# Splitting the attention probabilities on GpSimd instead of VectorE, with a new order of the pieces on every engine

## The chip, the cores and the metric

The kernel runs on one Trainium2 chip as one program on its eight cores. Cores do not talk to each other: each takes 384 tokens of one of four sequences (352 kept by the first core of a pair, 160 by the second, the rest is overlap). The metric is the time of one execution in device microseconds, taken on the slowest of the eight cores. The median of three runs stands for a kernel.

## The reference

```python
x = _layernorm(x + cron_root_attn(x, Wq, Wk, Wv, Wo))        # 16 query heads, 4 KV heads of 8; x is (4, 512, 128)
h = x
for i in range(6):                                           # DEPTH layers, 16 heads of 64, windows of 32
    q, k, v = split(shift_tokens(h) @ Wqkv[i])
    q = l2norm(q) * q_scale[i]; k = l2norm(k) * k_scale[i]
    q, k = rotary(q), rotary(k)                              # with a scale that depends on the position
    sim = einsum(q, keys of own and preceding window) * 8    # masked
    h = softmax(sim) @ v -> @ Wo[i] + h                      # the attention of a layer
    t = layernorm(shift_tokens(h)) * g[i] + bln[i]
    a, gate = split(t @ W1[i] + b1[i])
    h = (a * gelu(gate)) @ W2[i] + b2[i] + h                 # the feed-forward of a layer
x = _layernorm(x + h)
```

## The kernel before, in words

**Tiling.** The 384 tokens of a core are three chunks of 128. A layer's attention is cut into units: one unit is one chunk and four of the 16 heads ("a quad", two pairs of heads), so a layer has 12 units, and the six layers have 72, numbered n = 0 to 71. In the first chunk of each layer but the first, 32 of the 128 columns are left out of the rotary and projection work. The first part (the sparse attention ahead of the layers, lines 462 to 559 for TensorE) takes about the first 35 us. Then a software pipeline runs over steps: `STEPS` goes from -6 to 77, and each engine has its own list of pieces for a step, written out by hand; `unit(step, lead, piece)` runs the piece for unit step + lead, and `chunk(step, since, piece)` runs a piece of the feed-forward for chunk m when step = 4(m+1) + since, so once in four steps. Every engine works its list strictly in order and waits on semaphores.

**A unit's way through the engines.** TensorE projects keys and queries (`project`, L599; c = 1 keys, c = 0 queries), each from a high and a low bf16 part in three products. ScalarE squares them (`squared`, L887), VectorE multiplies them by the rotary tables (`products`, L1120: `sined` goes to `rsin`, `cosined` to `rsum`), SyncE exchanges lanes of `rsin` by DMA (`cross`, L423), GpSimd adds the result (`add`, L1273) and makes the low part of the squares (`lower_squares`, L1265). TensorE sums the squares (`sum_squares`, L627, L629), VectorE floors them (L1125), ScalarE makes the inverse norms with a logarithm and an exponential (`log_norms` L892, `norms` L900), GpSimd makes their low part (L1280), TensorE spreads them (`spread_norms`, L642), VectorE scales the keys (`normalise_keys`, L1132). TensorE makes the values (`values`, L612), ScalarE copies them out (`copy_values`, L921), GpSimd lowers them (`lower_values`, L1285). `project` of queries and `values` share a PSUM bank: the next projection waits until ScalarE has copied the values. TensorE makes the scores (L661, L668), VectorE finds the peak (L1142) and subtracts it (`shift`, L1148), ScalarE takes the exponentials with a sum (`exponents`, L912, eight instructions), VectorE inverts the sums (L1154) and multiplies (`divide`, L1158, into `pn`), then splits the probabilities into a high and a low bf16 part in place (`lower_probs`, L1164) and transposes them (`turn`, L1171, `pn` to `pT`). TensorE multiplies with the values in two halves (`mix`, L699), and ScalarE and VectorE each copy half of the result into `heads` (`keep_heads`, L931 and L1181).

**A chunk's feed-forward** uses `heads` of four units: `out_project` in four parts (L719, fp32), `residual` on VectorE (L1187), centring and variance on TensorE (L729, L730, L735), square, logarithm and exponential on ScalarE (L937, L942, L947), `ln_scale` and `ln_shift` on VectorE (L1192, L1199), `up` in two parts on TensorE (L743), `gates` on ScalarE (L954) between two loads of a function table (L958), `hidden` on VectorE (L1205), `down` on TensorE (L751), `next_x` on VectorE (L1216), `next_tokens` on ScalarE (L854, L856), `lower_x` on GpSimd (L1297). The feed-forward of the last two chunks runs after the last step. GpSimd also splits the next layer's weights, one pair of heads a step in eight of a layer's twelve steps (`lower_weights`, L1258); ScalarE scales the next layer's rotary tables in four of them (L850).

**SyncE's queue** has, for each unit in turn: the two lane exchanges of the unit two ahead, one or two moves of values into `v_before`, and one load of weights.

**Names the change touches:** `pn` (two buffers, `R2 = 2`), `lower_probs` (L1161 to L1164), `divide` (L1156 to L1159), `turn` (L1166 to L1171), and the four lists of pieces: TensorE from L763, ScalarE from L981, VectorE from L1223, GpSimd from L1321.

Of the kernel before, what the change touches and what calls it, by code (L numbers as in the profile page):

```python
# [16 lines left out]
U32 = mybir.dt.uint32  # L17
# [103 lines left out]
def build(nc, ins, out):  # L121
    with ExitStack() as ctx:
# [57 lines left out]
        pn = sb("pn", [P, R2, COLS])  # L180
# [270 lines left out]
        def _(pe):  # L451
# [311 lines left out]
            for step in STEPS:  # L763
                fill(step)
                first_last_norm(step, 1, z_variance)
                unit(step, -3, mix, 0)
                early_chunk(step, 4, up, 1, f_xn, f_gates)
                unit(step, 0, scores)
                chunk(step, 3, ln_centre)
                fill(step)  # L770
                unit(step, -3, mix, 1)
                unit(step, 1, spread_norms)
                early_chunk(step, 4, up, 0, f_gate, f_up)
                first_last_norm(step, 0, z_centre)
                chunk(step, 1, out_project, 0)
                norm_a(tick(step))
                chunk(step, 3, ln_var)
                unit(step, 1, values)
                chunk(step, 2, out_project, 2)
                fill(step)  # L780
                unit(step, 3, project, 1)
                unit(step, 2, sum_squares)
                chunk(step, 2, out_project, 3)
                chunk(step, 1, out_project, 1)
                early_chunk(step, 4, down)
                unit(step, 3, project, 0)
                fill(step)
            up(LAST_FF - 1, 1, f_xn, f_gates)
# [13 lines left out]
        def _(act):  # L802
# [178 lines left out]
            for step in STEPS:  # L981
                chunk(step, 5, next_tokens)
                early_chunk(step, 4, table, GELU)
                early_chunk(step, 4, gates)
                early_chunk(step, 4, table, LN_EXP)
                first_last_norm(step, 1, z_square)
                unit(step, -1, exponents)
                chunk(step, 3, ln_square)
                norm_a(tick(step))
                unit(step, -3, keep_heads)  # L990
                chunk(step, 3, ln_log)
                unit(step, 1, copy_values)
                chunk(step, 3, ln_rstd)
                unit(step, 3, squared, 1)
                next_rotary(step + 1, 4)
                first_last_norm(step, 2, z_rstds)
                unit(step, 2, log_norms)
                unit(step, 3, squared, 0)
                unit(step, 2, norms)
# [10 lines left out]
        def _(dve):  # L1010
# [145 lines left out]
            def divide(n):  # L1156
                dve.wait_ge(recips, n + 1)
                dve.tensor_tensor(by_head(pn[:, n % R2, :]), by_head(pe_[:, n % R3, :]),  # L1158
                                  PS[:, B_S, SUMS].unsqueeze(2).to_broadcast([P, 4, 2 * WIN]), ALU.mult).then_inc(normed, 1)  # L1159

            def lower_probs(n):  # L1161
                dve.wait_ge(normed, n + 1)
                words = pn[:, n % R2, :]
                dve.tensor_tensor(part(words, LOW), words, part(words, HIGH), ALU.subtract).then_inc(probs, 1)  # L1164

            def turn(n):  # L1166
# [4 lines left out]
                dve.transpose(pT[:, n % R3, :].bitcast(U32), pn[:, n % R2, :].bitcast(U32)).then_inc(turned, 1)  # L1171
# [51 lines left out]
            for step in STEPS:  # L1223
                unit(step, -1, invert_sums)
                norm_a(tick(step))
                unit(step, 0, shift)
                unit(step, 2, floor_squares)
                chunk(step, 3, ln_scale)
                chunk(step, 3, ln_shift)
                unit(step, -1, divide)  # L1230
                early_chunk(step, 4, next_x)
                unit(step, 3, products, 1, 1)
                chunk(step, 2, residual)
                unit(step, -1, lower_probs)
                unit(step, 3, products, 0, 1)
# [159 lines left out]
```

## Time and profile before

| | us |
|---|---|
| median of 3 runs | 426.95 (426.37 to 430.14) |
| profiled execution, its own time | 418.71 |
| its span on the slowest core (core 6) | 416.9 |
| spans of the eight cores | 412.7 to 416.9 |

The profile is of one execution; its time of 418.71 lies 1.8 above its span and 8.24 below the median of the runs shown. PE is TensorE's matmuls, PEld its weight loads, DVE is VectorE, ACT ScalarE, POOL GpSimd, SP SyncE. A timeline row gives start, duration, engine, line, operation, tiles, shape and count, and in brackets the idle time before it and what ended it. A row of the chain of waits gives start, length and the engine and line that held the end up. In a table of stretches each row has the length, then each engine's busy time (and its instructions), the granted share of TensorE's clock, the share of the DMA engines and GB/s. Busy times of consecutive instructions overlap a little, so the distance from start to start says more than the duration.

### The profile page before, as it was taken

To read this page: it belongs to the slowest core of one execution; us is meant where nothing else is said; L and a number is where in the kernel's file an instruction comes from. 1 tells how busy PE (TensorE), PEld (TensorE's weight loads), DVE (VectorE), ACT (ScalarE), POOL (GpSimd) and SP (SyncE) were. 2 spreads that over 40 slices of the span, in tenths; PEclk is the share of its full clock that TensorE was granted. 3 is DMA by queue.
4 is the path that set the end of the run, shared out by engine and by line. 5 is a ranking of instruction groups with operands and counts; after the bars stand their busy time and mean duration, and the time that the engine had idled before them with its cause. 6 is when DMAs were issued, how large, how long until landed. Compare 5 with 4: busy or idle time off the path is not lost.

```text
span 416.9 us, 23259 instructions; the slowest of 8 cores (412.7 to 416.9 us)
## 1 busy us (share of the span) xinstructions
PE 383.0 (92%) x8769; PEld 314.0 (75%) x8785; DVE 358.3 (86%) x1151; ACT 325.5 (78%) x1278; POOL 290.2 (70%) x513
## 2 busy tenths in 40 slices
PE   7877889999999999999999999999899899999896
PEld 3665656888788787878787888878787778787674
DVE  5875599999999998999998999999899889999713
ACT  3574487788889989798879898898989697978525
POOL 0475879878678886689785878967797857686200
PEclk9998999999999999999999999999999999999969
DMA  7800254544543444434344534444433433232000
GB/s 198 265 2 27 84 141 132 135 115 132 147 129 108 129 139 133 142 106 140 112 141 119 142 106 148 124 123 141 132 120 119 130 105 100 67 103 76 22 2 19
DMA packets 36108, 47.46 MB, mean 114 GB/s; under 512 B 6688, under 2 KB 24992, under 8 KB 36000
## 3 DMA queue, kind: packets, MB, share of 16 engines
q1 hardware_dynamic: 35424, 45.64, 36.8%
q8 instruction: 72, 1.18, 1.4%
q14 instruction: 36, 0.29, 0.3%
q10 hardware_dynamic: 576, 0.35, 0.3%
HBM read 18.24 MB, written 0.20 MB: 44 GB/s over the span
## 4 chain that ended last, share of the span: by engine, by line
PE 59%; ACT 24%; issue 6%; DVE 4%; DMA 2%; SPq 2%; POOL 1%; ACTq 0%; DVEq 0%; POOLq 0%
PE PS L699 12%; ACT L958 10%; PE PS L719 10%; PE PS L599 10%; ACT pe L912 5%; PE PS L668 5%; PE PS L612 4%; PE PS L642 4%; ACT gate L954 3%; PE PS L661 3%; PE PS L455 2%; DMA crossed<-rsin 2%; PE PS L729 2%; PE PS L735 2%; PE PS L627 1%
## 5 line engine op out<-in xcount | busy, mean ns | idle before, releaser
L1265 POOL TENSOR_TENSOR sq_lo<-sq 128x256 bf16<-128x256 f32 (+1 forms) x144 | 88.2, 613 | 51.1 <-ACT sq L887 51.1
L1273 POOL TENSOR_TENSOR rsum<-rsum,crossed 128x256 f32<-128x256 f32 (+1 forms) x144 | 99.8, 693 | 11.3 <-DMA crossed<-rsin 11.0
L912 ACT ACTIVATE pe<-sh,rn 128x64 f32<-128x64 f32 x288 | 96.2, 336 | 1.5 <-DVE sh L1148 0.9
L599 PE MATMUL PS<-xs,w_qkv 128*128 128x128 bf16 (+1 forms) x864 | 71.0, 216 | 9.4 <-ACT v_own L921 7.7
L887 ACT ACTIVATE sq<-PS 128x256 f32<-128x256 f32 (+1 forms) x144 | 52.6, 365 | 23.3 <-PE PS L599 21.9
L599 PEld LDWEIGHTS PS<-xs,w_qkv 128*128 128x128 bf16 x864 | 57.5, 99 | 16.7 <-issue 11.8
L699 PE MATMUL PS<-pT,v_before 32*128 32x64 bf16 x1584 | 64.6, 191 | 1.1 <-DVE pT L1171 0.6
L699 PE MATMUL PS<-pT,v_own 32*128 32x64 bf16 x1584 | 63.1, 189 | 0.1
L1120 DVE TENSOR_TENSOR rsin<-PS,rot 128x256 f32<-128x256 f32 (+1 forms) x144 | 57.1, 397 | 4.8 <-ACT sq L887 4.0
L699 PEld LDWEIGHTS PS<-pT,v_before 32*128 32x128 bf16 x1584 | 43.3, 94 | 17.8 <-issue 3.2
L1120 DVE TENSOR_TENSOR rsum<-PS,rot 128x256 f32<-128x256 f32 (+1 forms) x144 | 56.5, 393 | 0.0
L912 ACT ACTIVATION_READ_ACCUMULATOR pe<-sh,rn 128x1 f32 x288 | 54.2, 188 | 0.0
L719 PE MATMUL PS<-heads,wo 128*128 128x128 f32 (+1 forms) x288 | 49.4, 297 | 0.6 <-issue 0.6
L699 PEld LDWEIGHTS PS<-pT,v_own 32*128 32x128 bf16 x1584 | 45.4, 93 | 0.2 <-issue 0.2
L1285 POOL TENSOR_TENSOR v_own<-v_own 128x256 bf16<-128x256 f32 x72 | 44.6, 620 | 0.2 <-ACT v_own L921 0.2
L958 ACT ACT_TABLE_LOAD x34 | 43.6, 1283 | 0.6
L719 PEld LDWEIGHTS PS<-heads,wo 128*128 128x128 f32 x288 | 39.3, 198 | 2.6 <-issue 0.4
L1258 POOL TENSOR_TENSOR w_qkv<-w_qkv 128x384 bf16<-128x384 f32 x48 | 41.2, 862 | 0.0
L1164 DVE TENSOR_TENSOR pn<-pn 128x256 bf16<-128x256 f32 x72 | 41.0, 570 | 0.1
L1181 DVE TENSOR_SCALAR heads<-PS 64x64 f32<-64x64 f32 (+1 forms) x96 | 31.0, 343 | 9.7 <-PE PS L699 7.8
L921 ACT ACTIVATE v_own<-PS 128x256 f32<-128x256 f32 x72 | 27.3, 379 | 11.9 <-PE PS L612 11.0
L612 PE MATMUL PS<-w_qkv,xs 128*128 128x256 bf16 x216 | 36.5, 277 | 0.0
(129 smaller groups left out, 892.8 us busy)
## 6 DMA issues: line engine op xcount, KB each, us to landing
crossed<-rsin SPq DMA_DIRECT2D x144, 128.0 KB, 2.7
w_qkv<-in_w_qkv SPq DMA_DIRECT2D x48, 192.0 KB, 3.4
v_before<-v_own SPq DMA_DIRECT2D x72, 96.0 KB, 2.1
w<-in_w SPq DMA_DIRECT2D x18, 192.0 KB, 2.9
wo<-in_wo SPq DMA_DIRECT2D x12, 256.0 KB, 3.2
v_before<-v_own SPq DMA_DIRECT2D x48, 32.0 KB, 1.9
rot<-in_rot SPq DMA_DIRECT2D x1, 768.0 KB, 6.4
wq_a_sb<-in_wq_a ACTq DMA_DIRECT2D x1, 256.0 KB, 4.2
```

Of the source, the lines that this page charges most:

```text
L599: last = pe.matmul(PS[:, B_PROJ + c, j * P + u:(j + 1) * P], part(w_qkv[:, l % 2, 2 * qd + j, c * P:(c + 1) * P], a), part(xs[:, tokens(s) ...
L612: last = pe.matmul(PS[:, B_PROJ, 0:COLS], part(xs[:, tokens(s)], a), v_words[:, :, :, b], start=(i == 0), stop=(i == 2))
L699: last = pe.matmul(out[:, g, j, half], v[side][k, j * P:(j + 1) * P, a], p[k, j, side, b], start=(side == 0 and i == 0), stop=(side == 1 a ...
L719: last = pe.matmul(PS[:, f_bank(m), columns(s, F_MIX)], wo[:, l % 2, hp, :], heads[:, hp, rest(s)], start=(hp == 0), stop=(hp == PAIRS - 1))
L887: act.activation(pairs_of(sq[:, n % R3, c, :])[:, :, u:], pairs_of(PS[:, B_PROJ + c, 0:COLS])[:, :, u:], ACT.Square).then_inc(squares[c], 1)
L912: last = act.activation(pe_[:, n % R3, cols], sh[:, n % R3, cols], ACT.Exp, scale=rn[:, n % R4, 2 * j + h:2 * j + h + 1], accum_out=total[ ...
L958: act.preload_act_table_set(name)
L1120: dve.tensor_tensor(pairs_of(out[:, n % R4, c, :])[:, :, u:], pairs_of(PS[:, B_PROJ + c, 0:COLS])[:, :, u:], table, ALU.mult).then_inc((co ...
L1258: pool.tensor_tensor(part(words, LOW), words, part(words, HIGH), ALU.subtract).then_inc(w_split, 1)
L1265: pool.tensor_tensor(pairs_of(sq_lo[:, n % R3, c, :])[:, :, u:], pairs_of(words)[:, :, u:], pairs_of(part(words, HIGH))[:, :, u:], ALU.sub ...
L1273: pool.tensor_tensor(pairs_of(rsum[:, n % R4, c, :])[:, :, u:], pairs_of(rsum[:, n % R4, c, :])[:, :, u:], pairs_of(crossed[:, n % R4, c, ...
L1285: pool.tensor_tensor(part(words, LOW), words, part(words, HIGH), ALU.subtract).then_inc(v_parts, 1)
```

## The change

`lower_probs` moves from VectorE's list to GpSimd's, with the same operation on the same operands, and `pn` gets a third buffer; `divide` then also waits for the transposition three units back. The lists of pieces of all four compute engines are written anew. SyncE's queue, the prologue ahead of the steps and the pieces after the last step stay.

```diff
-        pn = sb("pn", [P, R2, COLS])
+        pn = sb("pn", [P, R3, COLS])
...
@@ tensor: for step in STEPS
-                fill(step)
-                first_last_norm(step, 1, z_variance)
-                unit(step, -3, mix, 0)
-                early_chunk(step, 4, up, 1, f_xn, f_gates)
-                unit(step, 0, scores)
-                chunk(step, 3, ln_centre)
-                fill(step)
-                unit(step, -3, mix, 1)
-                unit(step, 1, spread_norms)
-                early_chunk(step, 4, up, 0, f_gate, f_up)
-                first_last_norm(step, 0, z_centre)
-                chunk(step, 1, out_project, 0)
+                unit(step, 1, values)
                 norm_a(tick(step))
-                chunk(step, 3, ln_var)
-                unit(step, 1, values)
-                chunk(step, 2, out_project, 2)
+                chunk(step, 2, out_project, 3)
                 fill(step)
                 unit(step, 3, project, 1)
+                fill(step)
+                early_chunk(step, 4, down)
+                chunk(step, 1, out_project, 1)
                 unit(step, 2, sum_squares)
-                chunk(step, 2, out_project, 3)
-                chunk(step, 1, out_project, 1)
-                early_chunk(step, 4, down)
                 unit(step, 3, project, 0)
+                chunk(step, 2, ln_centre)
+                chunk(step, 0, out_project, 0)
+                first_last_norm(step, 0, z_centre)
                 fill(step)
+                fill(step)
+                unit(step, -2, mix, 0)
+                chunk(step, 1, out_project, 2)
+                chunk(step, 2, ln_var)
+                early_chunk(step, 3, up, 1, f_xn, f_gates)
+                unit(step, 1, scores)
+                unit(step, -2, mix, 1)
+                early_chunk(step, 3, up, 0, f_gate, f_up)
+                first_last_norm(step, 1, z_variance)
+                unit(step, 2, spread_norms)
@@ scalar: for step in STEPS
-                chunk(step, 5, next_tokens)
+                unit(step, 1, norms)
                 early_chunk(step, 4, table, GELU)
                 early_chunk(step, 4, gates)
                 early_chunk(step, 4, table, LN_EXP)
+                chunk(step, 3, ln_square)
+                unit(step, -1, exponents)
+                chunk(step, 3, ln_log)
+                chunk(step, 3, ln_rstd)
                 first_last_norm(step, 1, z_square)
-                unit(step, -1, exponents)
-                chunk(step, 3, ln_square)
+                unit(step, -3, keep_heads)
+                unit(step, 1, copy_values)
+                first_last_norm(step, 2, z_rstds)
+                next_rotary(step, 4)
+                unit(step, 3, squared, 1)
                 norm_a(tick(step))
-                unit(step, -3, keep_heads)
-                chunk(step, 3, ln_log)
-                unit(step, 1, copy_values)
-                chunk(step, 3, ln_rstd)
-                unit(step, 3, squared, 1)
-                next_rotary(step + 1, 4)
-                first_last_norm(step, 2, z_rstds)
+                chunk(step, 4, next_tokens)
                 unit(step, 2, log_norms)
                 unit(step, 3, squared, 0)
-                unit(step, 2, norms)
@@ vector: divide, turn
+                if n >= R3:
+                    dve.wait_ge(turned, n - R3 + 1)
-                dve.tensor_tensor(by_head(pn[:, n % R2, :]), by_head(pe_[:, n % R3, :]),
+                dve.tensor_tensor(by_head(pn[:, n % R3, :]), by_head(pe_[:, n % R3, :]),
...
@@ vector: for step in STEPS
-                unit(step, -1, invert_sums)
+                unit(step, 3, products, 1, 1)
+                unit(step, 3, products, 0, 1)
+                first_last_norm(step, 3, z_scale)
+                unit(step, 3, products, 0, 0)
+                unit(step, -1, turn)
                 norm_a(tick(step))
-                unit(step, 0, shift)
-                unit(step, 2, floor_squares)
-                chunk(step, 3, ln_scale)
-                chunk(step, 3, ln_shift)
-                unit(step, -1, divide)
-                early_chunk(step, 4, next_x)
-                unit(step, 3, products, 1, 1)
-                chunk(step, 2, residual)
-                unit(step, -1, lower_probs)
-                unit(step, 3, products, 0, 1)
-                unit(step, 3, products, 0, 0)
                 unit(step, 1, find_peaks)
-                unit(step, 3, products, 1, 0)
+                early_chunk(step, 3, hidden)
                 unit(step, -2, keep_heads)
                 unit(step, 2, normalise_keys)
-                early_chunk(step, 3, hidden)
-                first_last_norm(step, 3, z_scale)
-                unit(step, -1, turn)
+                unit(step, 0, invert_sums)
+                chunk(step, 1, residual)
+                unit(step, 0, divide)
+                early_chunk(step, 3, next_x)
+                unit(step, 3, floor_squares)
+                chunk(step, 2, ln_scale)
+                chunk(step, 2, ln_shift)
+                unit(step, 1, shift)
+                unit(step, 4, products, 1, 0)
@@ gpsimd
+            def lower_probs(n):
+                pool.wait_ge(normed, n + 1)
+                words = pn[:, n % R3, :]
+                pool.tensor_tensor(part(words, LOW), words, part(words, HIGH), ALU.subtract).then_inc(probs, 1)
...
@@ gpsimd: for step in STEPS
-                unit(step, 2, lower_squares, 0)
-                chunk(step, 5, next_tokens)
                 unit(step, 0, lower_values)
                 unit(step, 1, add, 0)
+                first_norm(tick(step), 6, lower_x)
+                unit(step, -1, lower_probs)
+                unit(step, 3, lower_squares, 1)
+                chunk(step, 4, next_tokens)
+                unit(step, 2, lower_norms)
+                unit(step, 2, add, 1)
+                unit(step, 3, lower_squares, 0)
                 next_weights(step - 2, 1)
                 chunk(step, 3, z_add)
-                unit(step, 3, lower_squares, 1)
-                first_norm(tick(step), 6, lower_x)
-                unit(step, 2, lower_norms)
-                unit(step, 2, add, 1)
```

## Rows read from the trace of the kernel before

**Rows 1.** The page: busy time of each engine, and the chain that ended last.
```profile
PE 383.0 (92%) x8769; PEld 314.0 (75%) x8785; DVE 358.3 (86%) x1151; ACT 325.5 (78%) x1278; POOL 290.2 (70%) x513
PE 59%; ACT 24%; issue 6%; DVE 4%; DMA 2%; SPq 2%; POOL 1%; ACTq 0%; DVEq 0%; POOLq 0%
```
**Rows 2.** Four stretches, each from one projection of queries to the next; PE, PEld, DVE, ACT, POOL.
```profile
184.10:188.38 4.28, 4.28 (x109) 3.69 (x110) 4.22 (x16) 4.22 (x20) 3.73 (x8) 1.00 0.35 94
188.38:192.78 4.40, 4.39 (x111) 3.61 (x110) 4.26 (x15) 3.45 (x17) 4.40 (x8) 1.00 0.53 156
192.78:197.08 4.30, 4.26 (x121) 3.56 (x121) 4.24 (x13) 3.57 (x18) 4.30 (x8) 1.00 0.48 143
197.08:203.66 6.58, 5.83 (x132) 4.99 (x133) 6.09 (x21) 6.38 (x21) 4.73 (x8) 1.00 0.46 139
```
**Rows 3.** The chain of waits in the last of these stretches.
```profile
198.13 1.28 ACT L958
...
199.67 0.57 ACT gate L954 x2
...
200.25 1.28 ACT L958
...
201.80 1.18 ACT pe L912 x7
```
**Rows 4.** Groups of instructions by line and shape: mean duration, idle time before.
```profile
L1285 POOL TENSOR_TENSOR v_own<-v_own 128x256 bf16<-128x256 f32 x72 | 44.6, 620 | 0.2 <-ACT v_own L921 0.2
...
L1164 DVE TENSOR_TENSOR pn<-pn 128x256 bf16<-128x256 f32 x72 | 41.0, 570 | 0.1
```
**Rows 5.** Line 1164 by itself: shortest, median and longest duration in ns.
```profile
L1164 DVE TENSOR_TENSOR pn<-pn x72: 428/455/1008, 52.9 to 394.8; 128x256 bf16<-128x256 f32 x72
```
**Rows 6.** GpSimd's timeline over a step with a weight split.
```profile
188.30 0.83 POOL L1258 TENSOR_TENSOR w_qkv<-w_qkv 128x384 bf16<-128x384 f32 x1
189.08 0.80 POOL L1265 TENSOR_TENSOR sq_lo<-sq 128x256 bf16<-128x256 f32 x1
...
190.68 0.61 POOL L1265 TENSOR_TENSOR sq_lo<-sq 128x256 bf16<-128x256 f32 x1
191.25 0.62 POOL L1285 TENSOR_TENSOR v_own<-v_own 128x256 bf16<-128x256 f32 x1
...
192.51 0.83 POOL L1258 TENSOR_TENSOR w_qkv<-w_qkv 128x384 bf16<-128x384 f32 x1
```
**Rows 7.** GpSimd's timeline near the start of the layers.
```profile
59.53 0.73 POOL L1273 TENSOR_TENSOR rsum<-rsum,crossed 128x256 f32<-128x256 f32 x1 [1.57 <-DMA crossed<-rsin]
```
**Rows 8.** The chain of waits at the end of the layers.
```profile
390.83 0.45 DVE pT L1171
...
391.38 0.43 DVE sh L1148
...
393.75 0.50 PE PS L761 x2
...
394.25 0.84 PE PS L699 x21
...
395.96 2.00 PE PS L719 x8
...
399.14 0.54 PE PS L455
...
400.44 1.15 PE PS L719 x4
```
**Rows 9.** Two stretches of the end, columns as in rows 2.
```profile
392.50:394.00 1.50, 0.64 (x4) 0.45 (x4) 1.40 (x4) 1.20 (x8) 0.00 (x0) 1.00 0.00 0
394.00:396.00 2.00, 1.93 (x51) 1.48 (x50) 1.14 (x4) 0.00 (x0) 0.00 (x0) 0.52 0.00 0
```
**Rows 10.** VectorE's timeline at the end: copy of the last heads, last residual sum.
```profile
400.48 0.43 DVE L1181 TENSOR_SCALAR heads<-PS 64x256 f32<-64x256 f32 x1 [3.57 <-PE PS L699]
402.91 0.29 DVE L1187 TENSOR_TENSOR xm<-PS,x 128x128 f32<-128x128 f32 x1 [2.00 <-PE PS L719]
```

More of the change, by code:

```diff
@@ L1157, in divide @@
                 dve.wait_ge(recips, n + 1)
-                dve.tensor_tensor(by_head(pn[:, n % R2, :]), by_head(pe_[:, n % R3, :]),
+                if n >= R3:
+                    dve.wait_ge(turned, n - R3 + 1)
+                dve.tensor_tensor(by_head(pn[:, n % R3, :]), by_head(pe_[:, n % R3, :]),
                                   PS[:, B_S, SUMS].unsqueeze(2).to_broadcast([P, 4, 2 * WIN]), ALU.mult).then_inc(normed, 1)
[L1161 to L1164, printed above, removed]
             def turn(n):
@@ L1170, in turn @@
                     dve.wait_ge(mixed, n - R3 + 1)
-                dve.transpose(pT[:, n % R3, :].bitcast(U32), pn[:, n % R2, :].bitcast(U32)).then_inc(turned, 1)
+                dve.transpose(pT[:, n % R3, :].bitcast(U32), pn[:, n % R3, :].bitcast(U32)).then_inc(turned, 1)
             def keep_heads(n):
```

## The prediction

> **What bounds the kernel now.** I read the page first. TensorE is busy for 383.0 us of 416.9 and VectorE for 358.3, and the chain that ended last lies on TensorE for 59%, on ScalarE for 24% and on VectorE for 4% [rows 1]. The reader is to see that VectorE is nearly as full as TensorE and yet almost never the last to arrive. A mean over the span does not tell stages apart, so the second view is a table of stretches. I cut the steady part at each projection of queries, which gives one stretch per step, and four of them make a chunk [rows 2]. Three are light (4.28, 4.40 and 4.30 us), and TensorE is busy in all or nearly all of each: 4.28, 4.39 and 4.26. The fourth is 6.58 long; there TensorE is busy for 5.83 and ScalarE for 6.38. The chain of waits inside it shows why [rows 3]: a table load of 1.28, the gates, a second table load of 1.28, then eight exponential instructions, and behind these the copies of heads and values that the next projection of queries waits for. So a chunk lasts 4.28 + 4.40 + 4.30 + 6.58 = 19.56 us: 12.98 at TensorE's pace and 6.58 at ScalarE's. There are 15 such chunks behind layer 0. The third view is GpSimd's share of the same stretches: 3.73, 4.40, 4.30 and 4.73, and in the second and third it does not rest at all [rows 2]. This engine gets the new work.
>
> **The change part by part.** *VectorE loses the split.* 72 instructions of 570 ns mean are 41.0 us [rows 4]. They spread from 428 to 1008 ns with a median of 455 [rows 5], so some are held up by something else. Beside the chain's 4% on VectorE this removal is worth little by itself: in a light stretch TensorE is still full behind it, and in the long one ScalarE is. If every light stretch came down to the shortest of the three, a chunk would gain 0.12 + 0.02, and 15 chunks 2.1 us. That is the bound on the good side; on the other side the removal can cost nothing. I take 0.5 of gain, because the chain seldom stands on VectorE.
>
> The Trainium skill says in "GPSIMD Engine Reference", section 8 (Key points), that GpSimd shares its SBUF interfaces with VectorE, and that VectorE instructions with two SBUF inputs contend with it. The split has both inputs in SBUF, so its spread in [rows 5] agrees, and by that rule both engines would lose their longest instructions. The sum above does not use this.
>
> *GpSimd gains it.* The price is known from a row of the same shape and types on the same engine: 620 ns [rows 4], and 0.57 from start to start when packed (190.68 to 191.25, [rows 6]). A step with a weight split runs from 188.30 to 192.51, 4.21 us without a pause [rows 6]. With 0.57 more it takes 4.78 at most. If the lengthening of line 1265 beside the split goes too (0.80 at 189.08 against 0.61 at 190.68, [rows 6]) it takes 4.59. Over a chunk GpSimd's work is 3.73 + 4.40 + 4.30 + 4.73 = 17.16; with 4 x 0.57 it is 19.44, or 18.68 less 4 x 0.19. Both are under 19.56, the upper one only just. In the three light stretches it then needs 13.8 to 14.3 where TensorE needs 12.98, and falls 0.8 to 1.4 behind. In the long stretch it rested 6.58 - 4.73 = 1.85, less the new 0.57 that is 1.28. So the lag is caught up once a chunk at the lower price, not quite at the upper. I take the lower, since the instruction beside which line 1265 is long is the one that leaves VectorE: cost 0. The high end of 0.1 a chunk (1.4 - 1.28) is 2 us, and more if the lag reaches a consumer in between, which is a rival below.
>
> *The added waits.* On GpSimd the split waits for `divide`. Behind it stand the low squares of the keys, the low norms, the second addition, the low squares of the queries and the weight split. In a long stretch `divide` follows the exponentials (201.80 + 1.18, [rows 3]) by about 0.6 (an instruction of the size of `shift`, 0.43 in [rows 8], and a reciprocal), which is when the squares of the next keys come in anyway. Their consumer, `sum_squares`, is a step later. Cost 0; if that cover went it would be up to 0.6 in each of 17 long stretches, 10 us. The transposition waits for GpSimd now instead of for VectorE's own order; it has moved ahead of the peak, behind three products, about 2 us after `divide`, so 0.62 fits. `divide`'s new wait for a transposition three units back is long met.
>
> *The order of units.* Written as a cycle, TensorE's list for units is the same as before, as the step only begins at another place; likewise ScalarE's. So the long stretch keeps its chain of table loads, gates, exponentials and copies: 0. The pieces of the feed-forward move by up to half a step, but none of them goes from a light stretch into the long one, where TensorE has 0.75 to spare: 0. `next_tokens` on ScalarE moves ahead of the squares of queries in the long stretch; it delays these, whose first consumer on TensorE is half a step off: 0. SyncE's queue keeps its order; the exchanges leave when VectorE has made the second `sined` product, which stands earlier now, and the value moves wait for GpSimd, which holds SyncE at most by the lag above.
>
> *The start.* GpSimd paces the first units, but there it also waited 1.57 for a lane exchange [rows 7], a gap as long as two and a half splits. I take 0.5 of gain, with 1 either way.
>
> *The end.* Here the order matters, since no new units hide a wait. Before, `mix` of unit 70 starts at 394.25, the first two parts of the last output projection take 2.00 at 395.96, `mix` of unit 71 follows with a filler of 0.54 between its halves, then come the other two parts, and the last residual sum starts at 402.91: 8.66 in all [rows 8, 10]. After the change the first part runs ahead of `mix` of unit 70 (-1.00, half of 2.00), and the filler no longer parts the halves (-0.54); the third part does. That exposes the copy of the last heads, 0.43 [rows 10], with its semaphores 0.5. `z_variance` (0.50 at 393.75) moves behind, but `shift` of unit 71 (391.38) now stands behind two VectorE instructions of the feed-forward, and `mix` of unit 70 waits for a copy behind unit 71's exponentials, so nothing is gained there. Sum: -1.0. All this ran at a granted clock of 0.52, the lower level of 1.2 GHz, after a stretch in which TensorE was busy for 0.64 of 1.50 [rows 9]. If the clock stayed at 2.4 GHz, the 6.5 us of TensorE work in it would halve, another -3. I take the middle, -2.5, with ends -1 and -4.
>
> The sum is -0.5 - 0.5 - 2.5 = -3.5 on the profiled execution's own 418.71: 415.2. The median of the runs lies 8.24 above that time, and I keep this distance: 423.5 us. A measurement of this kernel can tell about 1%, 4.3 us, from no change.
>
> **The rivals.** *First: GpSimd becomes the bound, and the kernel gets slower.* Place: light steps with a weight split, six in a layer, in five layers. Price: 4.78 instead of 12.98 / 3 = 4.33, so 0.45 x 30 = 13.5; less 2.5 at the end, +11: 438. It decides once the lag reaches TensorE inside a chunk, at its score or sum pieces. For it: GpSimd is already full in two stretches of four. Against it: the sum of 18.68 is under 19.56.
>
> The Trainium skill, "GPSIMD Engine Reference", section 4.1 (Engine selection), tells one to keep elementwise work with two inputs on VectorE, GpSimd being about twice as slow. By its 1.96 on the shortest split, 428 ns, my estimate is 0.84 a split and about 20.5 a chunk, over the 19.56, which leads to this rival; the row of 620 ns for the same shape does not bear that factor out.
>
> *Second: VectorE's fullness is the true bound.* It is busy for 4.22 of 4.28 and 6.09 of 6.58 [rows 2], and its late products and key scalings may set when TensorE starts without showing in the chain. Then a chunk could fall to TensorE's own busy sum, 4.28 + 4.39 + 4.26 + 5.83 = 18.76, 0.8 less, 12 over 15 chunks, and with the end 14.5: 412.5. Against it: the chain's 4%, and the long stretch, where ScalarE does not get shorter.
>
> *Third: nothing comes of it.* The split only changes its engine, and the end loses by exposed copies what it gains by order: 427.
>
> **How the numbers follow.** The forecast has 0.50; its own range from the bounds (-2.1 - 1 - 4 to 0 + 1 + 2 - 1, some more for order effects at each junction) is 419.5 to 429. Second rival 0.23, first 0.17, third 0.10. The range of 412 to 434 leaves out a third of the second rival and most of the first, 0.2 together. Faster by over 1% (under 422.7): nearly all of the second rival and 0.4 of the forecast, 0.42. Slower by over 1% (over 431.2): most of the first rival, 0.16. Within 1%: 0.42.
>
> **What would show it.** Right: VectorE's busy time near 317, GpSimd's near 335, `lower_probs` at about 0.62 on GpSimd, the long stretch still 6.5 to 6.9 with ScalarE full, light stretches within 0.1 of before, and some 2.5 less from `mix` of unit 70 to the last residual sum. Wrong towards the first rival: light stretches of 4.6 and more where weights are split, with TensorE waiting for lines of GpSimd. Wrong towards the second: light stretches clearly under 4.28 or long ones under 6.5. If the long stretch became shorter, my reading of ScalarE's chain would be wrong.

## The result, and the profile after

The median of 21 runs is 431.5 us (427.89 to 434.59), that of 21 runs of the kernel before 430.09 (422.28 to 434.45). The ratio of the fast runs alone is given as 1.0243, with a 95% interval of 1.016 to 1.0326, and in a repeat of the same kernel as 0.9916 (0.9773 to 1.0059): in nearly every run of either kernel some cores are granted about 0.91 of TensorE's clock over the span and the others 0.97 to 0.99, so the slowest core tells mostly of that. From here on I compare the mean span of the cores above 0.965, with its standard error. In the repeat (after_again), on one chip, the kernel before takes 414.9 +- 0.3 us by it and the changed one 417.4 +- 0.3: slower by 2.5 +- 0.4 us, 0.6%. The 21 runs of the result itself give 419.4 +- 0.3 for the changed kernel and no spans by core for the kernel before, so the loss may be larger. The forecast was 3.5 us faster.

The rows of after are of core 7 of its profiled execution (its own time 427.89, span of this core 419.2, granted clock 0.975). The page, busy times and chain, to be set beside [rows 1]:

```profile
PE 390.6 (93%) x8785; PEld 315.4 (75%) x8785; DVE 335.8 (80%) x1079; ACT 327.4 (78%) x1278; POOL 323.6 (77%) x585
...
PE 65%; ACT 19%; issue 7%; DVE 5%; DMA 2%; POOL 1%; SPq 1%; ACTq 0%; DVEq 0%; POOLq 0%
```

VectorE lost 22.5 us, GpSimd gained 33.4, and TensorE, whose work is the same, is busy for 7.6 us more, part of it at the lower clock. The chain has more of TensorE in it and hardly any GpSimd (1%, as before). The four stretches that answer to [rows 2], same columns:

```profile
182.89:187.47 4.58, 4.51 (x110) 3.78 (x111) 4.21 (x15) 4.46 (x20) 4.34 (x8) 1.00 0.33 104
187.47:191.76 4.29, 4.29 (x110) 3.61 (x110) 3.87 (x14) 3.29 (x17) 4.29 (x9) 1.00 0.36 111
191.76:196.05 4.29, 4.29 (x125) 3.54 (x122) 4.07 (x13) 4.03 (x18) 4.29 (x8) 1.00 0.45 140
196.05:202.63 6.58, 5.86 (x132) 4.95 (x132) 5.30 (x19) 6.52 (x21) 5.94 (x11) 1.00 0.37 117
sum 19.74, PE 18.94 PEld 15.88 DVE 17.45 ACT 18.30 POOL 18.86; mean PE 4.74 PEld 3.97 DVE 4.36 ACT 4.57 POOL 4.72
```

The reader is to see that the long stretch is the same to the hundredth, 6.58. Of the light ones the first is 0.30 longer, where ScalarE is now busy for 4.46, and the other two are 0.12 shorter in sum, which makes the chunk's 0.18 us more. This is one chunk on one core: in the medians over the cores in the third layer the three long stretches take 6.51, 6.93 and 6.58 before and 6.52, 6.65 and 6.57 in after_again, so one of the three got shorter. GpSimd's sum is 18.86, forecast 18.68. Its timeline over a step with a weight split, beside [rows 6], and its split by itself (shortest, median, longest in ns), beside [rows 4, 5]:

```profile
188.17 0.62 POOL L1281 TENSOR_TENSOR pn<-pn 128x256 bf16<-128x256 f32 x1
188.74 0.62 POOL L1261 TENSOR_TENSOR sq_lo<-sq 128x256 bf16<-128x256 f32 x1
...
192.76 0.62 POOL L1281 TENSOR_TENSOR pn<-pn 128x256 bf16<-128x256 f32 x1
```
```profile
L1281 POOL TENSOR_TENSOR pn<-pn x72: 607/617/633, 52.0 to 397.7; 128x256 bf16<-128x256 f32 x72
```

From one split to the next the step takes 4.59 us, which is the lower value worked out. The end, with VectorE's row of the last residual sum below it, beside [rows 8, 10], and two stretches of it, beside [rows 9]:

```profile
395.11 0.42 DVE sh L1148
...
396.99 0.28 ACT heads L931
397.26 0.24 issue
397.50 0.63 PE PS L699 x24
...
399.00 1.15 PE PS L719 x4
...
403.54 1.08 PE PS L719 x4
```
```profile
404.66 0.29 DVE L1184 TENSOR_TENSOR xm<-PS,x 128x128 f32<-128x128 f32 x1 [1.38 <-PE PS L719]
```
```profile
395.90:397.50 1.60, 0.43 (x4) 0.27 (x4) 0.87 (x3) 1.51 (x10) 0.00 (x0) 1.00 0.00 0
397.50:405.50 8.00, 7.94 (x114) 6.41 (x115) 1.75 (x5) 1.43 (x4) 1.06 (x2) 0.52 0.01 2
```

From `mix` of unit 70 (397.50) to the last residual sum (404.66) are 7.16 us, against 8.66 [rows 8, 10], at the same granted 0.52. So the order saved 1.50 there, and the clock fell to its lower level (1.2 GHz) again, behind a stretch in which TensorE was busy for 0.43 of 1.60.

### The profile page after: what moved, and what is told of

Its sections match the earlier page's. It is cut to its first block, busy times and chain, and to the rows that moved or that the text cites. A ratio compares the mean times of both kernels' runs of the same rounds, so it can differ in the third digit from the quotient of the medians.

```text
span 426.1 us, 23345 instructions; the slowest of 8 cores (419.2 to 426.1 us)
## 1 busy us (share of the span) xinstructions
PE 401.2 (94%) x8785; PEld 325.0 (76%) x8785; DVE 336.7 (79%) x1079; ACT 327.5 (77%) x1278; POOL 323.9 (76%) x585
## 4 chain that ended last, share of the span: by engine, by line
PE 67%; ACT 16%; issue 6%; POOL 4%; DVE 3%; DMA 2%; SPq 2%; ACTq 0%; POOLq 0%; DVEq 0%
PE PS L599 11%; PE PS L699 11%; PE PS L719 9%; ACT L958 7%; PE PS L612 6%; PE PS L455 5%; PE PS L668 5%; PE PS L642 4%; PE PS L743 3%; ACT gate L954 2%; DMA crossed<-rsin 2%; ACT pe L912 2%; PE PS L751 2%; PE PS L661 2%; PE PS L627 2%
## 5 line engine op out<-in xcount | busy, mean ns | idle before, releaser
L1261 POOL TENSOR_TENSOR sq_lo<-sq 128x256 bf16<-128x256 f32 (+1 forms) x144 | 84.4, 586 | 5.3 <-ACT sq L887 5.2
L1281 POOL TENSOR_TENSOR pn<-pn 128x256 bf16<-128x256 f32 x72 | 44.5, 619 | 47.3 <-DVE pn L1160 47.1
L599 PE MATMUL PS<-xs,w_qkv 128*128 128x128 bf16 (+1 forms) x864 | 73.8, 222 | 4.4 <-ACT v_own L921 1.7
L699 PE MATMUL PS<-pT,v_before 32*128 32x64 bf16 x1584 | 65.8, 193 | 2.2 <-ACT heads L931 2.1
L699 PE MATMUL PS<-pT,v_own 32*128 32x64 bf16 x1584 | 64.4, 192 | 0.0
L1120 DVE TENSOR_TENSOR rsin<-PS,rot 128x256 f32<-128x256 f32 (+1 forms) x144 | 53.1, 399 | 3.2 <-ACT sq L887 2.5
L719 PE MATMUL PS<-heads,wo 128*128 128x128 f32 (+1 forms) x288 | 52.1, 307 | 1.1 <-issue 1.1
L699 PEld LDWEIGHTS PS<-pT,v_own 32*128 32x128 bf16 x1584 | 46.4, 95 | 0.0
L719 PEld LDWEIGHTS PS<-heads,wo 128*128 128x128 f32 x288 | 40.6, 204 | 5.9 <-issue 2.8
L612 PE MATMUL PS<-w_qkv,xs 128*128 128x256 bf16 x216 | 38.4, 288 | 0.2 <-issue 0.2
L931 ACT ACTIVATE heads<-PS 64x64 f32<-64x64 f32 (+1 forms) x96 | 26.5, 301 | 15.2 <-PE PS L699 14.7
```

Source lines behind the costliest of these rows:

```text
L599: last = pe.matmul(PS[:, B_PROJ + c, j * P + u:(j + 1) * P], part(w_qkv[:, l % 2, 2 * qd + j, c * P:(c + 1) * P], a), part(xs[:, tokens(s) ...
L612: last = pe.matmul(PS[:, B_PROJ, 0:COLS], part(xs[:, tokens(s)], a), v_words[:, :, :, b], start=(i == 0), stop=(i == 2))
L699: last = pe.matmul(out[:, g, j, half], v[side][k, j * P:(j + 1) * P, a], p[k, j, side, b], start=(side == 0 and i == 0), stop=(side == 1 a ...
L719: last = pe.matmul(PS[:, f_bank(m), columns(s, F_MIX)], wo[:, l % 2, hp, :], heads[:, hp, rest(s)], start=(hp == 0), stop=(hp == PAIRS - 1))
L1120: dve.tensor_tensor(pairs_of(out[:, n % R4, c, :])[:, :, u:], pairs_of(PS[:, B_PROJ + c, 0:COLS])[:, :, u:], table, ALU.mult).then_inc((co ...
L1261: pool.tensor_tensor(pairs_of(sq_lo[:, n % R3, c, :])[:, :, u:], pairs_of(words)[:, :, u:], pairs_of(part(words, HIGH))[:, :, u:], ALU.sub ...
```

## The experiments

All are told by the mean span as above; "layer" is the shortest distance over the eight cores from the score of unit 35 to that of unit 47 in the profile (three chunks), and "end" runs from the first score product of unit 71 to the end of the span, lowest and highest core. The standard errors take the cores of a set as independent, and the sets come from four chips.

| run | span, us | layer | end | median of runs |
|---|---|---|---|---|
| kernel before (four sets) | 414.9, 414.9, 414.7, 415.1 | 57.99 | 25.7 to 28.3 | 427.8 to 428.4 |
| after_again | 417.4 +- 0.3 | 58.37 | 26.3 to 27.1 | 429.4 |
| e1_split_back | 423.8 +- 0.3 | 59.47 | 26.8 to 27.2 | 433.5 |
| e2_split_alone | 417.2 +- 0.6 | 58.72 | 25.6 to 28.3 | 430.5 |
| e5_pe_act_order | 458.2 +- 0.2 | 65.57 | 26.5 to 27.0 | 469.9 |
| f4_split_alone_late | 418.3 +- 0.3 | 58.82 | 25.6 to 28.3 | 430.6 |
| f5_after_split_late | 431.4 +- 0.2 | 60.94 | 26.8 to 27.5 | 439.8 |
| g3_before_none | 415.0 +- 0.5 | 57.89 | 25.6 to 28.4 | 428.8 |
| g4_after_none | 416.8 +- 0.3 | 58.34 | 26.3 to 27.1 | 428.0 |
| f3_end_fill | 417.6 +- 0.4 | 58.35 | 27.0 | 427.3 |
| g1_fill_two | 414.6 +- 0.3 | 58.33 | 23.6 | 424.9 |
| g2_before_fill | 412.4 +- 0.3 | 57.97 | 25.0 | 426.4 |
| f1_up_behind_norms | 417.3 +- 0.3 | 58.26 | 26.6 to 27.2 | 430.1 |
| h1_tokens_back | 413.7 +- 0.4 | 58.26 | 23.6 | 424.2 |
| h2_out_back | 421.5 +- 0.3 | 59.67 | 23.1 | 433.0 |
| h3_before_out_moved | 426.3 +- 0.3 | 60.38 | 25.8 | 437.8 |
| h4_before_end_moved | 413.4 +- 0.4 | 57.97 | 25.8 | 426.9 |

The column "layer" stands for one layer of six. The five distances between the scores of units 11, 23, 35, 47, 59 and 71, each the shortest over the cores, sum to 290.0 us before and 291.3 in after_again; the fourth of them got shorter (59.25 to 58.74), the fifth grew most (56.72 to 57.55).

**The split and the orders, taken apart.** The first question was which half of the change costs: by theory 'order' the new order of the pieces, by theory 'GpSimd' the split's new place. after_again is the changed kernel itself.

> The changed kernel once more, as a mark for the other runs. Both theories: 0.5 to 1.0% slower than before, that is some 418 us of span on cores with a granted clock above 0.965, where the profile of before has 413 to 417.

e1_split_back, the new orders with the split on VectorE:

```
+ (VectorE)  unit(step, 3, products, 1, 1)
+            unit(step, -1, lower_probs)
- (GpSimd)   unit(step, -1, lower_probs)
```

> All orders of the changed kernel and its three buffers, but the split runs on VectorE again, behind the first product. Theory 'order' (the new order of the pieces costs about 3 us, the split's place nothing): no faster than the changed kernel, spans of 417 to 420 us on cores with a granted clock above 0.965. Theory 'GpSimd' (the split makes GpSimd late, and that costs the 3 us): back to the kernel before, spans of 413 to 416.

e2_split_alone, the old orders with the split on GpSimd and three buffers:

```
- (VectorE)  unit(step, -1, lower_probs)
+ (GpSimd)   unit(step, -1, lower_probs)
             unit(step, 3, lower_squares, 1)
```

> All orders of the kernel before; only the split moves to GpSimd, behind the first addition, with three buffers. Theory 'order': within 1 us of before, spans of 413 to 416 us on cores with a granted clock above 0.965. Theory 'GpSimd': 2 to 4 us slower, spans of 417 to 420.

e5_pe_act_order, the two step lists of TensorE and ScalarE exchanged whole in the kernel before:

> The kernel before with the changed kernel's order on TensorE and ScalarE alone; VectorE, GpSimd and the split stay as before. Theory 'order', with the cost on these two engines: spans of 417 to 420 us on cores with a granted clock above 0.965, and an end from the last projection of queries no shorter than the 33 to 36 us of before. If the cost lies in VectorE's new order, or theory 'GpSimd' holds: 413 to 416.

Neither theory holds. The split alone costs 2.3 us, the new orders alone 8.9 (with the split on VectorE at this one place), and both together 2.5; within the new orders moving the split to GpSimd is worth 6.3. The orders of the engines belong together: two of them without the others cost 43 us. What e2 lost is seen in part in TensorE's waits (us in total, times, longest), first of before on core 3, then of e2 on core 5:

```profile
PE PS L599 <- ACT v_own L921: 8.0, 16, 0.7
PE PS L751 <- DVE hid L1205: 2.3, 11, 0.3
```
```profile
PE PS L599 <- ACT v_own L921: 7.7, 15, 0.7
...
PE PS L642 <- POOL rn_lo L1276: 1.4, 6, 0.3
...
PE PS L751 <- DVE hid L1202: 0.9, 5, 0.2
```

In e2 TensorE waits six times for GpSimd's low parts of the norms, where before has one such wait of 0.4; over the span its waits for VectorE's `hid` shrink by 1.4. In the one layer of the table, 0.7 us longer in e2, two waits for the low norms take 0.4. That is TensorE late by GpSimd, as in the first rival, at another piece and a smaller price.

**Is it the wait at the split, or the load?** In e2 GpSimd's longest rest by far is at the split, behind the division: 56.9 us in all.

```profile
L1281 POOL TENSOR_TENSOR pn<-pn 128x256 bf16<-128x256 f32 x72 | 44.5, 619 | 56.9 <-DVE pn L1160 56.9
```

f4 moves the split to the end of GpSimd's step in the old orders; f5 does the like in the new ones:

```
(f4, GpSimd)  unit(step, 3, lower_squares, 1)
              first_norm(tick(step), 6, lower_x)
              unit(step, 2, lower_norms)
              unit(step, 2, add, 1)
+             unit(step, -1, lower_probs)
(f5, GpSimd)  unit(step, 2, lower_norms)
+             unit(step, -1, lower_probs)
(f5, VectorE) unit(step, 1, find_peaks)
+             unit(step, -1, turn)
```

> All orders of the kernel before, the split on GpSimd as in e2_split_alone, but at the end of GpSimd's step, three instructions later. In e2 GpSimd rested 14.8 us over 24 units, all of it at the split, which waits for the division, while its result is needed some 2 us later. Theory 'blocked queue' (what e2 lost is the work that stands behind that wait): the loss of 2.3 us goes, spans of 413 to 415.5 us on cores with a granted clock above 0.965. Theory 'full' (GpSimd's sum with the split is the cost, wherever it stands): 416.5 to 418.5 as in e2.

> The changed kernel with the split behind the low squares of the keys and the low norms on GpSimd, and the transposition behind the peak on VectorE. Theory 'blocked queue': the 11.4 us that GpSimd rests at the split in 24 units become useful, 1 to 3 us less than the changed kernel's 417.4 on cores with a granted clock above 0.965. If the changed kernel loses its time on TensorE and at its two ends alone: within 0.7 us of 417.4.

The theory of the blocked queue fell: in f4 that rest is down to 4.0 us and f4 is no faster than e2, and f5 is 14 us slower than the changed kernel. Nor is it the split's own result that comes late: in e2 and in f4 the transposition, which needs it, waits for GpSimd 0.3 us in all. TensorE's waits in f5 (core 6) name the keys, which VectorE now scales behind the later transposition; that this is the whole cause was not tried by itself.

```profile
PE PS L627 <- DVE keys L1132: 7.2, 19, 0.6
```

g3 and g4 leave the split out altogether: the division writes the upper halves and the lower parts stay zero, so the lower part's product with the values is one with zeros. The transposition then waits for the division itself.

```
- dve.tensor_tensor(by_head(pn[:, n % R3, :]), ...)
+ dve.tensor_tensor(by_head(part(pn[:, n % R3, :], HIGH)), ...)
- unit(step, -1, lower_probs)
```

> The kernel before without the split on any engine: the division writes the upper parts only, the lower parts stay zero. What VectorE's relief is worth, with no load on GpSimd. Theory 'GpSimd's load' (what e2_split_alone lost is GpSimd's 0.57 us a unit): spans of 412.5 to 415 us on cores with a granted clock above 0.965. Rival 'VectorE's timing' (that VectorE runs ahead and its instructions fall beside others is itself the loss): 416.5 to 418.5, as in e2 and f4.

> The changed kernel without the split on any engine, in the same way. Theory 'GpSimd's load': 1.5 to 3 us less than the changed kernel's 417.4 on cores with a granted clock above 0.965. If what the changed kernel loses lies in TensorE's new order of pieces: 416.7 to 418.

g3 is the kernel before to 0.3 +- 0.5 us, so VectorE's relief is worth nothing that can be told, and what e2 and f4 lose beside their own runs of before (2.3 and 3.4) comes with the split's work on GpSimd. How it reaches TensorE is shown for e2 in part; f4's new waits, in front of a projection, have no releaser in the profile. The third buffer was not tried alone. g4 gains 0.6 +- 0.4 on the changed kernel, which is not clear of noise: in the new orders the load costs little, and some 2 us of its loss have nothing to do with the split.

**The clock at the end.** `keep_clock(B_NORM, 4)` issues four filler products of zeros on TensorE.

```
(f3)      + if step >= UNITS - 1: keep_clock(B_NORM, 4)
(g1)      + if step in (UNITS - 1, UNITS): keep_clock(B_NORM, 4)
            unit(step, -2, mix, 0)
(g2, before) + if step in (UNITS, UNITS + 1): keep_clock(B_NORM, 4)
            unit(step, -3, mix, 0)
```

> The changed kernel with four filler products ahead of the first half of the mix in each step from that of unit 69 on, where TensorE waits for the copy of heads. Theory 'clock' (the waits at the end let the granted clock fall to its lower level for some 10 us): the end, 26.3 to 27.0 us from the last score on, gets 2 to 4 us shorter. Rival: the clock falls all the same and the fillers stand in the way, 0 to 2 us longer.

> The changed kernel with four filler products ahead of the first half of the mix in the steps of units 69 and 70 alone. In f3_end_fill the stretch from the mix of unit 70 to the last centring took 5.94 us against 8.17, but sixteen more fillers stood on the path behind it. Theory 'clock': the end from the last score on takes 24 to 25.5 us instead of 26.9, and spans fall to 414.5 to 416 us on cores with a granted clock above 0.965. Rival (the gain of f3 was paid back by waits, not by its own fillers): 26.3 us or more, spans of 417 to 418.

> The kernel before with the same four fillers ahead of the mix of units 69 and 70. Before, the end from the last score on takes 25.7 us on cores where the clock is at its lower level shortly and 28.3 where it is long. Theory 'clock': 24.5 to 26 us on all cores, spans of 413 to 414 us instead of 414.9 on cores with a granted clock above 0.965. Rival: the fillers stand in the way, no core under 25.7.

f3 kept the clock up and gained nothing, as its fillers in the later steps stood on the path (from its chain of waits):

```profile
403.23 3.45 PE PS L455 x16
```

g1 has fillers in two steps alone, and its end is 23.6 on every core, 3.2 us shorter than the mean of 26.8. The granted clock from the last score to the end is 0.79 to 0.93 before, 0.74 to 0.81 in after_again and 0.96 to 1.00 in g1. Two stretches of g1, core 3, columns as in [rows 2]:

```profile
389.00:393.00 4.00, 3.94 (x118) 2.85 (x119) 3.10 (x10) 2.50 (x14) 1.32 (x3) 1.00 0.11 29
393.00:403.00 10.00, 9.21 (x137) 6.30 (x137) 3.32 (x10) 4.71 (x16) 1.07 (x2) 1.00 0.01 2
```

TensorE has hardly a pause and the granted clock stays at 1.00, 2.4 GHz, through both. With the clock up in both, the new order ends 1.4 us sooner (23.6 against 25.0).

**The order of the pieces.** f1 and h1 each put one piece back where it was, h2 three; h3 puts the changed kernel's places into the kernel before (h1 and h2 on top of g1, h3 and h4 on g2).

```
(f1, TensorE) unit(step, 2, spread_norms)
+             early_chunk(step, 3, up, 0, f_gate, f_up)
(h1, ScalarE)
+             chunk(step, 5, next_tokens)
              unit(step, 1, norms)
              ...
-             chunk(step, 4, next_tokens)
(h2, TensorE) unit(step, 2, sum_squares)
+             chunk(step, 0, out_project, 0)
+             chunk(step, 1, out_project, 1)
              ...
              unit(step, 2, spread_norms)
+             chunk(step, 1, out_project, 2)
(h3, TensorE)
+             chunk(step, 1, out_project, 0)
              unit(step, -3, mix, 0)
+             chunk(step, 2, out_project, 2)
              ...
              unit(step, 1, values)
+             chunk(step, 2, out_project, 3)
              ...
+             chunk(step, 1, out_project, 1)
              unit(step, 2, sum_squares)
(h4)          as h3, if step >= UNITS
```

> The changed kernel with the first half of the feed-forward's first product behind the spread norms on TensorE, as before the change, not ahead of them. Theory 'neighbours' (TensorE's pieces cost more beside their new neighbours and the product waits for the gates): 0.1 to 0.3 us less per chunk, 2 to 4 us less than 417.4 on cores with a granted clock above 0.965. Without it: within 0.7 us of 417.4.

> g1_fill_two with one edit: on ScalarE the next tokens of the feed-forward stand behind the squares of queries again, as before the change. Theory 'next tokens' (0.64 us of ScalarE ahead of the squares in the long stretch cost steady time): layers of 58.0 to 58.2 us between scores instead of 58.4, 1 to 2 us less than g1's 414.6 on cores with a granted clock above 0.965. Theory 'neighbours' (TensorE's output projection, values and first product cost more where they stand now): within 0.7 us of 414.6.

> g1_fill_two with the parts 0, 1 and 2 of the output projection at neighbours like those before the change: 0 and 1 between the sums of squares and a projection of queries, 2 between the spread norms and the values. Theory 'neighbours': these 96 products take 13.2 us in six chunks after the change and 12.1 before; they go to 12.2 to 12.6, and layers to 58.0 to 58.2 us, 1 to 3 us less than 414.6 on cores with a granted clock above 0.965. Theory 'next tokens' or 'waits elsewhere': the products get shorter but waits grow by as much, within 0.7 us of 414.6.

> The other way round: g2_before_fill with the four parts of the output projection where the changed kernel has them, all else as before. Theory 'neighbours': the 96 products take some 13 us in six chunks, layers go from 58.0 to 58.3 or more, the end from the last score on from 24.95 to 24 or less. Rival: layers stay at 58.0.

> g2_before_fill with the four parts of the output projection at the changed kernel's places in the last chunk alone. The new order at the end is worth 24.95 - 23.56 = 1.4 us by g1 and g2: an end of 23.4 to 24.2 us from the last score on, spans of 410.8 to 411.8 us on cores with a granted clock above 0.965, against 412.4 and the 414.8 of before. Rival (the gain at the end needs the new orders on the other engines too): no less than 24.7.

f1 changes nothing. h1 gains 0.9 +- 0.5 on g1 (1.4 when each is set against its own runs of before), at the edge of noise by the spans; the stretches show it more clearly. Its first stretch on core 2, beside the 4.58 above, and ScalarE's timeline in it, first of after, then of h1:

```profile
183.29:187.54 4.25, 4.25 (x109) 3.67 (x110) 4.11 (x14) 4.14 (x20) 3.88 (x8) 1.00 0.36 116
```
```profile
183.41 0.31 ACT L854 ACTIVATE xs<-x 64x128 f32<-64x128 f32 x1
183.73 0.31 ACT L856 ACTIVATE xs<-x 64x128 f32<-64x128 f32 x1
184.06 0.21 ACT L892 ACTIVATE lognorm_sb<-sumsq_sb 128x8 f32<-128x8 f32 x1
184.18 0.37 ACT L887 ACTIVATE sq<-PS 128x256 f32<-128x256 f32 x1
```
```profile
183.82 0.21 ACT L894 ACTIVATE lognorm_sb<-sumsq_sb 128x8 f32<-128x8 f32 x1
183.92 0.37 ACT L889 ACTIVATE sq<-PS 128x256 f32<-128x256 f32 x1
184.18 0.31 ACT L856 ACTIVATE xs<-x 64x128 f32<-64x128 f32 x1
```

The two halves of the next tokens no longer stand ahead of the norms' logarithm and the squares, and the stretch is 0.33 shorter. By medians over the cores that is so in one chunk of a layer (4.50 to 4.24); in the other two the stretch does not change.

h2 and h3 cost 6.9 and 13.9 us against their bases. One layer in before (core 3), after_again (core 5) and h2 (core 2), columns as in [rows 2]:

```profile
209.94:267.93 57.99, 55.33 (x1401) 47.09 (x1397) 54.48 (x182) 50.81 (x208) 46.05 (x84) 1.00 0.41 129
```
```profile
211.94:270.45 58.51, 56.15 (x1399) 46.96 (x1396) 51.08 (x170) 51.18 (x207) 51.60 (x96) 1.00 0.42 128
```
```profile
215.51:275.27 59.76, 55.69 (x1399) 46.94 (x1397) 51.04 (x170) 51.17 (x207) 51.71 (x96) 1.00 0.41 126
```

With the same products TensorE is busy for 0.82 us more in a layer after the change, and rests 0.30 less (2.36 against 2.66). h2 takes back 0.46 of the busy time, and the rests grow to 4.07. The 96 products of six chunks' output projection take 12.1 us before and 13.2 in after_again, from their start to that of the next piece, 12.0 in h2 and 12.9 in h3. TensorE's waits in h2 and in h3 (core 1) show who is late now:

```profile
PE PS L719 <- DVE x L1215: 8.1, 14, 0.6
PE PS L743 <- ACT gate L956: 6.4, 15, 0.5
PE PS L627 <- DVE keys L1134: 4.6, 12, 0.6
```
```profile
PE PS L719 <- DVE heads L1183: 4.1, 17, 0.6
```

So the neighbours of a piece do cost TensorE time, as expected, but in h2 the place that is cheaper for TensorE is dearer by what it waits for on VectorE. The waits shown for h3 are 4.1 of its 13.9; the rest was not traced. h4 misses too: the new order of the last chunk without the other engines' orders ends at 25.8, later than g2.

The experiments point to versions that beat both kernels: g2 is 2.2 +- 0.4 us under the kernel before in the mean span (0.5%), h4 1.8 +- 0.5 and h1 1.4 +- 0.4; by the median of runs h1 is at 424.2, g2 at 426.4 and h4 at 426.9, with 428.4 for the kernel before in each set.

## Why the prediction was wrong, point by point

- *VectorE loses the split: -0.5.* It is worth nothing in the old orders (g3, 0.3 +- 0.5). VectorE's busy time fell by 22.5 instead of the 41.0 that carried it to 317, as durations in this trace overlap. The second rival, VectorE's fullness as the true bound, is excluded for the old orders.
- *GpSimd gains it: 0.* The prices were right (0.62, a step of 4.59, a chunk of 18.86; its busy time rose by 33.4 and not by 44.6, as durations overlap here too), and the load still costs: 2.3 to 3.4 in the old orders, and 0.6 +- 0.4 in the new ones. The sum over a chunk was under TensorE's, but in e2 low parts came late inside it, up to 0.3 at a time. In the old orders this is the first rival at about a fifth of its price.
- *One split, by itself.* It took a median of 455 ns on VectorE [rows 5] and takes 617 on GpSimd, 607 to 633. The Trainium skill says in "GPSIMD Engine Reference", section 4.1 (Engine selection), to keep two-input elementwise work on VectorE, GpSimd being about twice as slow. The direction agrees with e2 and not with e1, where the split was dearer on VectorE; the factor does not, with 617 against 455. The spread of 428 to 1008 ns on VectorE follows GpSimd: 36 of the 72 splits of before (core 6) began while one of its 128x256 or 128x384 instructions had 0.15 us or more to run, and each of them ended 0.30 to 0.32 us after that instruction. The Trainium skill speaks of such contention over the shared SBUF interfaces in the same page, section 8 (Key points), and the trace agrees.
- *The added waits: 0.* GpSimd rests at the split for the division, and f4 shows that this rest is not what costs.
- *The long stretch keeps its chain: 0.* Nearly right: 6.58 and 6.58 here, but one of a layer's three long stretches fell from 6.93 to 6.65, and the reason was not followed.
- *The pieces move by half a step, and next tokens stand ahead of the squares: 0.* This step failed. `next_tokens` cost 0.9 +- 0.5 (h1): the first light stretch of one chunk in a layer has no room for a late pair of squares. And TensorE's own time in a layer grew by 0.82, of which less waiting gave back only a part; some 0.55 of it is the output projection beside its new neighbours. I had counted pieces and not whom each stands beside. A layer grew by some 0.4 with no split at all (g4 beside g3).
- *The start: -0.5 +- 1.* No gain is seen: on the cores above 0.965 the first score comes at 46.4 and 46.1 us in two executions of the changed kernel (after, after_again) and at 45.7 before; it varies by 3 us among cores, so its cost stays open.
- *The end: -2.5.* The order's term, -1.0, measured -1.5 on core 7 beside core 6 of before, and -1.4 in g1 against g2. The clock's term, -1.5, failed, and in sign: the end takes 26.76 in the mean (after_again) where g1 with the clock up takes 23.56, a loss of 3.2, and before 27.25 against 24.96 in g2, a loss of 2.3. So the change added 0.9 where 1.5 of gain was forecast. Before, four of the eight cores had a shorter stay at the lower level (an end of 25.7 to 26.8, a granted clock of 0.84 to 0.93 over it); after the change none had more than 0.81. I saw one core of before, and took it for all.

Of the miss of 6.0 us, 2.0 lie at the end (forecast -2.5, measured -0.5): the clock's term missed by about 2.4, and the order's gave 0.4 more than forecast. The other 4.0 lie ahead of it, where -1.0 was forecast and the span left over is about +3.0: no gain from VectorE or the start, the `next_tokens`, the pieces' neighbours on TensorE and, if at all, GpSimd's load. These were not taken apart to the last microsecond. That each was only summed as zero or as a gain hides the interaction: the same split costs 2.3 us in one set of orders and saves 6.3 in another. Why the orders alone cost 8.9 us with the split on VectorE was not followed further.

## What to carry to other kernels

In a kernel whose queues are ordered by hand, cost a move together with the order it is made for, and count for each piece its neighbours, its sources and its consumers. An engine that has room in the sum of a chunk can still be late within it. Where the clock falls behind a wait at the end, as here, a few fillers in that wait were cheap, and those in later steps stood on the path. What one core shows at the end is to be looked up on the others before it is taken for all.

## What the runs showed of the hardware

Eight fillers of some 0.22 us each (four took 0.86 in f3's chain of waits), in waits of about one us, kept the granted clock at 1.00 through these waits and took 3.2 us off the end (g1). The same 96 products of the output projection took 12.1 us in six chunks before, 13.2 in after_again, 12.0 in h2 and 12.9 in h3, by the places where they stand.

In before, a split on VectorE that met a running 128x256 or 128x384 instruction of GpSimd ended some 0.3 us behind that instruction, as in the two rows below; the 36 of 72 that met none, or only its last 0.13 us, took 0.43 to 0.46.

```profile
193.30 0.61 POOL L1265 TENSOR_TENSOR sq_lo<-sq 128x256 bf16<-128x256 f32 x1
193.49 0.73 DVE L1164 TENSOR_TENSOR pn<-pn 128x256 bf16<-128x256 f32 x1
```
